# Filling the contraction rows of an attention kernel's matmuls: 48- and 49-row tiles become 63 and 64 rows, a one-row matmul becomes 128 rows

### What does this kernel compute?

```python
# attention 2: one head, 128 channels
alpha = jnp.einsum('bci,bcj->bij', q, k) * C ** (-0.5)
alpha = jax.nn.softmax(alpha, axis=-1)
out = jnp.einsum('bcj,bij->bci', v, alpha)
# attention 3: HEADS = 8, hd = 16
attn = jnp.einsum('bhdi,bhdj->bhij', q, k) * temp[None]
attn = jax.nn.softmax(attn, axis=-1)
out = jnp.einsum('bhdj,bhij->bhdi', v, attn)
```

### Which lines change?

The packed head tiles get 64 rows each instead of 49: rows 0 to 47 as before, rows 48 to 62 zero in `qp` and one in `kp`, and the row of maxima moves to row 63. The maxima matmuls contract 63 rows, the score matmuls 64. The row of maxima of attention 2 stands in row 0 of a 128-row buffer of zeros, is written by one DMA instead of two, and is added by a matmul over all 128 rows of `ones_r`. Two memsets on VectorE come in at the start, `qp` (128x4096) and `nmrow` (128x1024).

```diff
+MAX_ROW = SPAN - 1            # SPAN = 64, PACK = 48
...
-        nmrow = sb("nmrow", [33, N], F32R)
+        nmrow = sb("nmrow", [128, N], F32R)
...
-                            for e in range(2):
-                                sp.dma_start(raw(nmrow[32 * e:32 * e + 1, :]).rearrange("p (a b) -> p a b", b=128), raw(nm2T[:])).then_inc(sem("nm2_row_in"), 16)
+                            if mb.is_number(0):
+                                sp.wait_ge(sem("k_ones"), 3)
+                            sp.dma_start(raw(nmrow[0:1, :]).rearrange("p (a b) -> p a b", b=128), raw(nm2T[:])).then_inc(sem("nm2_row_in"), 16)
...
-                                r = SPAN * (hd % 2) + PACK
+                                r = SPAN * (hd % 2) + MAX_ROW
...
+                v.memset(raw(qp[:]), 0.0).then_inc(sem("k_ones"), 1)
+                v.memset(raw(nmrow[:]), 0.0).then_inc(sem("k_ones"), 1)
                 v.memset(raw(kp[:]), 1.0).then_inc(sem("k_ones"), 1)
...
-                        wait(pe, sem("nm2_row_in"), bt, 32)
+                        wait(pe, sem("nm2_row_in"), bt, 16)
...
-                        mm(ps[:, SB + (u + e) % 3, :], ones_r[32 * e:32 * e + 1, :], half(nmrow[32 * e:32 * e + 1, :], h), stop=False)
+                        mm(ps[:, SB + (u + e) % 3, :], ones_r[:], half(nmrow, h), stop=False)
...
-                    m, rows = (GH * mg + i) // 2, slice(SPAN * (i % 2), SPAN * (i % 2) + PACK)
+                    m, rows = (GH * mg + i) // 2, slice(SPAN * (i % 2), SPAN * (i % 2) + MAX_ROW)
...
-                            rows = slice(SPAN * (i % 2), SPAN * (i % 2) + PACK + 1)
+                            rows = slice(SPAN * (i % 2), SPAN * (i % 2) + MAX_ROW + 1)
```

More of the change, by code:

```diff
@@ L627, in pack @@
                     if bt.is_number(0):
-                        sp.wait_ge(sem("k_ones"), 1)
+                        sp.wait_ge(sem("k_ones"), 3)
                 for dst, parts in ((qp[:, hd // 2, :], (q3h, q3l, q3h)), (kp[:, hd // 2, :], (k3h, k3h, k3l))):
@@ L1520, in passes @@
                     pe.wait_ge(sem("wo_in"), 16)
-                    pe.wait_ge(sem("k_ones"), 1)
+                    pe.wait_ge(sem("k_ones"), 3)
                 heads, attention = bt.exists(), (bt + 1).exists()
```

### What did one profiled run look like?

One profiled execution on the slowest core, in us unless ns is written; L12 is line 12 of the kernel. 1 busy time (PEld: TensorE's weight loads), 2 busy tenths in 40 slices (PEclk: granted clock), 3 DMA queues, 4 the chain that ended last, 5 costly groups with the idle time before them and its releaser, 6 DMA issues.

```text
span 1939.1 us, 20839 instructions
## 1 busy us (share of the span) xinstructions
PE 1667.5 (86%) x6481; PEld 729.4 (38%) x6481; DVE 1053.8 (54%) x1902; ACT 817.7 (42%) x1514; POOL 218.7 (11%) x201
## 2 busy tenths in 40 slices
PE   6679779989899998999899998999899979976893
PEld 2335435433443344334343344334443334322220
DVE  3434575747367644757376644856376726475301
ACT  1013202556146632655146632655246614652650
POOL 5003002100220013000210013000210021000000
PEclk6778858999889887989789888988789878896855
DMA  2000112020210311030200321030200220202001
GB/s 48 22 22 6 25 24 50 6 50 17 59 20 1 77 38 35 7 77 2 60 20 2 77 44 31 6 77 12 49 18 16 51 48 19 62 12 48 23 1 34
DMA packets 34003, 62.94 MB, mean 32 GB/s; under 512 B 16022, under 2 KB 18270, under 8 KB 33888
## 3 DMA queue, kind: packets, MB, share of 16 engines
q1 hardware_dynamic: 32800, 60.97, 14.9%
q0 software_dynamic: 1088, 0.53, 0.3%
HBM read 18.56 MB, written 4.53 MB: 12 GB/s over the span
## 4 chain that ended last, share of the span: by engine, by line
PE 50%; issue 26%; DVE 8%; SPq 7%; ACT 4%; DMA 3%; POOL 2%; DVEq 0%; POOLq 0%; ACTq 0%
PE ps L1252 49%; DVE mx L1198 3%; DMA kp<-k3l 3%; SPq L631 3%; SPq L605 2%; ACT p L933 2%; SPq L652 1%; POOL x L737 1%; DVE x L1147 1%; DVE mv L1050 0%; POOL mv L730 0%; SPq L613 0%; DMA invw<-inverse_sums 0%; DVE mx L1194 0%; DVE x L1152 0%
## 5 line engine op out<-in xcount | busy, mean ns | idle before, releaser
L1198 DVE TENSOR_REDUCE mx<-ps 128x1 f32<-128x512 f32 x1024 | 645.0, 682 | 292.8 <-PE ps L1252 292.5
L933 ACT ACTIVATE p<-ps 128x512 f32<-128x512 f32 x1024 | 552.9, 601 | 358.3 <-PE ps L1252 356.1
L1252 PE MATMUL ps<-kp,qp 48*128 48x512 f32 x1024 | 439.6, 537 | 111.8 <-DMA kp<-k3l 83.7
L1252 PE MATMUL ps<-qp,kp 49*128 49x512 f32 x1024 | 410.0, 505 | 22.6 <-ACT p L933 17.9
L1252 PEld LDWEIGHTS ps<-qp,kp 49*128 49x128 f32 x1024 | 178.8, 207 | 369.9 <-ACT p L933 226.0
L1252 PE MATMUL ps<-p,vt 128*32 128x512 f32 x2048 | 309.7, 680 | 4.8 <-ACT p L933 4.2
L1252 PEld LDWEIGHTS ps<-kp,qp 48*128 48x128 f32 x1024 | 188.9, 214 | 232.7 <-issue 125.0
L898 ACT ACTIVATE p<-ps 128x512 f32<-128x512 f32 x128 | 76.4, 597 | 231.8 <-PE ps L1252 226.6
L1252 PE MATMUL ps<-p,vT 128*128 128x512 f32 x256 | 158.3, 715 | 0.0
L769 POOL TENSOR_TENSOR acc<-acc,p 128x512 f32<-128x512 f32 x96 | 123.6, 1287 | 179.2 <-ACT p L898 178.9
L1194 DVE TENSOR_REDUCE mx<-ps 128x1 f32<-128x512 f32 x128 | 85.8, 687 | 50.1 <-PE ps L1252 49.8
(11 more groups left out here) (187 smaller groups left out, 1458.8 us busy)
## 6 DMA issues: line engine op xcount, KB each, us to landing
qp<-q3h SPq DMA_DIRECT2D x128, 64.0 KB, 2.6
kp<-k3h SPq DMA_DIRECT2D x128, 64.0 KB, 2.5
xin<-in_x SPq DMA_DIRECT2D x8, 512.0 KB, 5.4
x<-inverse_sums SPq DMA_DIRECT2D x8, 512.0 KB, 3.6
acc<-inverse_sums SPq DMA_DIRECT2D x16, 256.0 KB, 3.6
qp<-q3l SPq DMA_DIRECT2D x64, 64.0 KB, 2.5
kp<-k3l SPq DMA_DIRECT2D x64, 64.0 KB, 2.6
x3a<-x SPq DMA_DIRECT2D x8, 512.0 KB, 4.1
```

Of the source, the lines that this page charges most:

```text
L933: a.activation(p3[:, s % 2, i, :], ps[:, SB + (u + 1) % 3, :], ACT.Exp).then_inc(sem("p3_ready"), 1)
L1198: v.tensor_reduce(mx3[:, i, c, h:h + 1], ps[:, bank, :], AX.X, ALU.max).then_inc(sem("mx3_ready"), 1)
L1252: return nc.tensor.matmul(o, l, r, start=start, stop=stop)
```

### How long did it take before?

| | us |
|---|---|
| median of 3 runs | 1956.65 |
| lowest and highest run | 1952.14 and 1960.46 |
| the profiled execution, its own time | 1940.89 |
| its span in the profile | 1939.1 |
| PE busy (matmuls) in the span | 1667.5 |
| DVE busy (VectorE) | 1053.8 |
| ACT busy (ScalarE) | 817.7 |
| mean granted TensorE clock, as a share of full speed | 0.832 |

### What did the forecast say?

TensorE was taken to bound most of the kernel, busy 1667.5 of 1939.1 us. The terms summed as 1956.65 - 5 (one-row matmuls) - 14 (clock) + 1 (memsets), about 1938 us, range 1900 to 1966 us.

### Faster or slower?

New time over old: 0.9853, so faster.

| | before | after |
|---|---|---|
| median, us | 1958.56 (4 runs) | 1927.76 (4 runs) |
| lowest and highest run, us | 1952.14, 1962.17 | 1916.16, 1934.16 |
| after to before | | 0.9853 (95% interval 0.981 to 0.9897) |
| the profiled execution, its own time, us | 1940.89 | 1934.16 |
| its span, us | 1939.1 | 1932.4 |

The change takes 1.5% off the time, some 30 us. The two profiled executions differ by only 7 us, because the one of before was a fast one: over 29 further runs of the kernel before, taken beside the experiments, the clock was 0.823 in the mean and the median 1956.61 us.

What follows compares the result with a forecast made beforehand.

Steps and rivals of the forecast that it cites:

- 14 us by the clock: Seven windows of dense heads' tiles: with filled rows the granted clock recovers earlier, 2 us saved in each, 14 us.
- The rows that were to show that filled rows count: Profile windows near 260 us (48-row matmuls, clock 0.50) and 80 us (full-row, 1.00), taken to suggest, without proof, filled rows count.
- 5 us by the one-row matmuls: Attention 2's row of maxima: stepping between small and full tiles costs more than overlap wins, 5 us saved over 64 pairs.
- The strongest way to slower: Rows do not move the clock, lost overlap costs 0.23 us a pair, 19 us with memsets: 1976 us; slower given 0.16.
- The memsets: Two added memsets, 4.3 us of VectorE early, where it has idle time; cost 0 to 4 us, 1 likely.

### Why was the prediction right, and where its sizes were off?

**The main cause.** TensorE bounds most of this kernel and spends part of its time at 1.2 GHz, and in the runs that part changed with the number of contraction rows that the matmuls fill, filler rows of zeros included. With the heads' tiles at 63 and 64 rows alone the kernel took 1937.36 us against 1956.61, at a mean clock of 0.839 against 0.823; cut the other way, to 39 and 40 rows, it took 2087.67 us against 1957.40, at 0.747. Columns, order and the half of the array in which a tile lies were the same in all three, and the memset that comes with the wider tiles gained nothing by itself (1962.86 us against 1957.40). With the whole change, timed again beside these, the kernel took 1924.70 us and the clock went from 0.823 to 0.853. The time at 1.2 GHz is twice the missing share of the span, 2 x 0.177 x 1953 = 691 us before and 2 x 0.147 x 1923 = 565 us after. Matmuls that took these 126 us at half speed take 63 us at full speed, so by this estimate the clock is worth 63 us at most, where TensorE alone sets the pace. 32 us came off the end; that the rest lies where another engine sets the pace is likely but not shown.

**Direction and time.** Forecast were 1938 us and 0.58 for faster by over 0.5%; measured was 1927.76, faster by 1.5%.

**"14 us by the clock"**, seven dense stretches of heads' tiles that recover 2 us earlier each, was the right mechanism, and the term was too small: the heads' rows alone gave 19 us. The place was right as well. From 355 to 1775 us, where these seven stretches lie, the clock was 0.87 before, 0.87 too with the memset of `qp` alone, and 0.89 in both traces of the whole change. By the two digits that is 369 us at half speed against 312, 8 us less for each stretch, worth up to 4 us at full speed. In the one at 860 us the clock was 0.61 instead of 0.50. One thing the forecast did not have: in the trace with the heads' rows alone the clock also came back in the last image (0.96 from 1865 to 1880 us), where it stayed at 0.50 before and with the whole change.

**The rows that were to show that filled rows count** (48-row matmuls, PE 89% busy, at 0.50 near 260 us; full-row ones, 63% busy, at 1.00 near 80 us) did not show it: with 63 rows the stretch near 260 us is still at 0.50. The two stretches differ in more than rows, for one in what came before them. The inference was right by luck there; what shows it are the runs with more and with fewer rows. With 39 and 40 rows one stretch of 62 us, TensorE busy for 61.33 of them, stayed at 1.2 GHz, while the kernel before did the same matmuls in 40 us at a clock of 0.93. The Trainium skill, page "TensorE: Matmul & The Clock Gate", section "Part 1: The HAM clock gate", says that the clock is set by how busy the engine has been; here an engine busy 61.33 of 62 us was held at the lower level, so busy time as the profile counts it does not by itself tell the level.

**"5 us by the one-row matmuls"**, a step between small and full tiles that costs more than running two small tiles side by side wins. Full tiles for that row alone gave 7 us by the ratio (0.9964, 0.9938 to 0.9990) and 10 us by the medians. The forecast counted from the pair to the second score product, 0.77 us against 0.69 for three full tiles, and left out the step from the full tiles ahead into the small ones. Counted as it did, the new piece is not shorter but 947.46 - 946.36 = 1.10 us, since the first full tile starts while the value products ahead are still running. From the value products on it is 1.72 us before and 1.55 us after, 0.17 us. Not every pair is of this kind: over the 44 of 64 that run at 2.4 GHz in the traces of before and of this row alone, the pieces became 5.3 us shorter together. So the 5 us are about what the shorter piece is worth, by a count that had the wrong steps in it, which is luck. The clock rose too, to 0.835 against 0.823, and a pair of 64-row matmuls, which fills the rows but keeps all the steps, also came to 1946.26 us, against 1956.61 before. How the 7 to 10 us divide stays open.

**The strongest way to slower**, 0.23 us of lost overlap for each pair and no help from the clock (1976 us), did not come: the overlap is lost, but the steps between tile sizes that went with it cost more in that piece, and the clock did move.

**The memsets**, 0 to 4 us, 1 likely: they lie in idle time of VectorE, which waits 8.69 us for TensorE behind them (13.76 us before), and the one of `qp` alone made no difference clear of the noise (1.0034, 0.9999 to 1.0069).

### What carries over to other kernels?

Where TensorE sets the pace and its granted clock is under 1 though it is dense with matmuls, look at the rows that the matmuls fill before looking for waits. In this kernel rows of zeros up to the size of the tile cost no time of their own (at full speed one score matmul of the heads starts a median of 0.23 us behind another, with 49 rows and with 64) and went with a higher clock, and trimming rows was a dear mistake. A step between full and small tiles cost 0.17 us more here than running two small tiles side by side won, in most of the pairs, so count a piece from the full tile ahead to the full tile behind. Where runs of one kernel scatter by a per cent with the clock, one trace against one trace says little on sizes; compare the mean clock over many runs.

### What was not expected of the hardware?

Nine rows fewer of 48 cost 6.4% of the whole kernel, while fifteen more gave 0.8%: the clock went from 0.823 to 0.747 one way and to 0.839 the other. Scaled from the gain, 11 us had been expected of the cut, and it cost 130; no run tells where between 39 and 48 rows the fall begins, or how it would go on above 64. And the filler counts although its products are zero: rows 48 to 62 hold zeros on one side and ones on the other, and the kernel with them was faster at a higher clock (0.9920, 0.9885 to 0.9955). The pair of 64-row matmuls in attention 2, 63 of the 64 rows of each zeros on one side, points the same way, but its interval reaches to 0.9999.
